# First attention: the output product in three rounded passes, with fewer slots for probabilities and z

## What was changed

z is written twice: ScalarE writes it rounded to fp32r (`z_hi`), and VectorE writes what is left (`z_lo`) from the same PSUM bank. GpSimd splits the output weights in the same way, once. The output product is then three fp32r matmuls in place of one in fp32. The next user of OUT waits for `z_lo`. The weights are first loaded into a part of V's second buffer that is not in use yet. To make room, `probs` has two slots for heads where it had four, and z five for pairs where it had eight.

```diff
-    SLOTS = 4
+    SLOTS, PROB_SLOTS, Z_SLOTS = 4, 2, 5
...
-        probs = sb("probs", [P, SLOTS, CAUSAL])
-        zT = sb("zT", [P, NPAIR, S])
+        probs = sb("probs", [P, PROB_SLOTS, CAUSAL])
+        z_hi, z_lo = (sb(n, [P, Z_SLOTS, S], F32R) for n in ("z_hi", "z_lo"))
+        wo_hi, wo_lo = (sb(n, [P, NPAIR, D], F32R) for n in ("wo_hi", "wo_lo"))
...
+            pool.wait_ge(bias_added, TT)
+            pool.tensor_copy(wo_hi[:, :, :], wo).then_inc(wo_split, 1)
+            pool.wait_ge(wo_split, 1)
+            pool.tensor_tensor(wo_lo[:, :, :], wo, wo_hi[:, :, :].bitcast(F32), ALU.subtract).then_inc(wo_split, 1)
+            pool.wait_ge(wo_split, 2)
...
-                if n >= SLOTS:
-                    dve.wait_ge(z_psum, (n - SLOTS) // 2 + 1)
-                dve.tensor_copy(probs[:, n % SLOTS, 1024:CAUSAL], ps[:, TURNED + 1024:TURNED + CAUSAL]).then_inc(taken_2, 1)
+                if n >= PROB_SLOTS:
+                    dve.wait_ge(z_psum, (n - PROB_SLOTS) // 2 + 1)
+                dve.tensor_copy(probs[:, n % PROB_SLOTS, 1024:CAUSAL], ps[:, TURNED + 1024:TURNED + CAUSAL]).then_inc(taken_2, 1)
...
+            def z_low(p):
+
+                dve.wait_ge(z_hi_ready, p + 1)
+                if p >= Z_SLOTS:
+                    dve.wait_ge(out_psum, 2 * ((p - Z_SLOTS) // QUAD + 1))
+                dve.scalar_tensor_tensor(out=z_lo[:, p % Z_SLOTS, :], in0=ps[:, OUT:OUT + S],
+                                         scalar=bv[:, p % NPAIR:p % NPAIR + 1], in1=z_hi[:, p % Z_SLOTS, :].bitcast(F32),
+                                         op0=ALU.add, op1=ALU.subtract).then_inc(z_lo_ready, 1)
...
+                if pair_of(n) is not None:
+                    z_low(pair_of(n))
                 for place in (FIRST, SECOND):
                     if out_part(n, place):
                         add_out(*out_part(n, place))
...
-                if p >= NPAIR:
-                    act.wait_ge(out_psum, 4 * (p // NPAIR - 1) + 2 * (p % NPAIR // QUAD + 1))
-                act.activation(zT[:, p % NPAIR, :], ps[:, OUT:OUT + S], ACT.Identity,
-                               bias=bv[:, p % NPAIR:p % NPAIR + 1]).then_inc(z_ready, 1)
+                if p >= Z_SLOTS:
+                    act.wait_ge(out_psum, 2 * ((p - Z_SLOTS) // QUAD + 1))
+                act.activation(z_hi[:, p % Z_SLOTS, :], ps[:, OUT:OUT + S], ACT.Identity,
+                               bias=bv[:, p % NPAIR:p % NPAIR + 1]).then_inc(z_hi_ready, 1)
...
-                pe.wait_ge(z_ready, NPAIR * i + QUAD * (quad + 1))
+                pe.wait_ge(z_hi_ready, NPAIR * i + QUAD * (quad + 1))
+                pe.wait_ge(z_lo_ready, NPAIR * i + QUAD * (quad + 1))
+                parts = ((z_hi, wo_hi[:, :, :]), (z_lo, wo_hi[:, :, :]), (z_hi, wo_lo[:, :, :]))
                 for p in range(QUAD * quad, QUAD * (quad + 1)):
                     for t in (0, 1):
-                        q0 = (2 * half + t) * P
-                        mm = pe.matmul(ps[:, OUT + t * D:OUT + (t + 1) * D], zT[:, p, q0:q0 + P], wo[:, p, :],
-                                       start=(p == QUAD * quad and t == 0), stop=(p == QUAD * (quad + 1) - 1 and t == 1))
+                        q0, slot = (2 * half + t) * P, (NPAIR * i + p) % Z_SLOTS
+                        for k, (z, w) in enumerate(parts):
+                            mm = pe.matmul(ps[:, OUT + t * D:OUT + (t + 1) * D], z[:, slot, q0:q0 + P], w[:, p, :],
+                                           start=(p == QUAD * quad and t == 0 and k == 0),
+                                           stop=(p == QUAD * (quad + 1) - 1 and t == 1 and k == 2))
...
                         weigh_v(pair_of(n))
-                        out_taken = (z_ready, pair_of(n) + 1)
+                        out_taken = (z_lo_ready, pair_of(n) + 1)
```

More of the change, by code:

```diff
@@ L205, in phase_l0_attention @@
         wq, wk, wv = (sb(n, [P, DC, H * DH0], BF16) for n in ("wq", "wk", "wv"))
-        wo = sb("wo", [P, NPAIR, D])
         bq, bk, bv = (sb(n, [P, NPAIR]) for n in ("bq", "bk", "bv"))
@@ L222, in phase_l0_attention @@
         row_probs = sb("row_probs", [P, 2, CAUSAL])
-        probs = sb("probs", [P, SLOTS, CAUSAL])
-        zT = sb("zT", [P, NPAIR, S])
+        probs = sb("probs", [P, PROB_SLOTS, CAUSAL])
+        z_hi, z_lo = (sb(n, [P, Z_SLOTS, S], F32R) for n in ("z_hi", "z_lo"))
+        wo_hi, wo_lo = (sb(n, [P, NPAIR, D], F32R) for n in ("wo_hi", "wo_lo"))
         WN = DC * H * DH0
+        wo = V[:, 1, :, :].rearrange("p t n -> p (t n)")[:, WN:2 * WN].rearrange("p (g m) -> p g m", m=D)
         stages = V[:, 1, :, :].rearrange("p t n -> p (t n)")[:, 0:WN], probs[:, :, :].rearrange("p s n -> p (s n)")[:, 0:WN]
@@ L245, in phase_l0_attention @@
         turned_013, turned_2, taken_013, taken_2 = (sem(n) for n in ("turned_013", "turned_2", "taken_013", "taken_2"))
-        z_psum, z_ready = sem("z_psum"), sem("z_ready")
+        z_psum, z_hi_ready, z_lo_ready, wo_split = (sem(n) for n in ("z_psum", "z_hi_ready", "z_lo_ready", "wo_split"))
         out_psum, bias_added, x_done = sem("out_psum"), sem("bias_added"), sem("x_done")
@@ L361, in _ @@
             pool.dma_start(bo[:, :], b_O.partition_broadcast(P)).then_inc(wts_ld, 16)
-            pool.dma_start(wo[:, :, :], W_O.rearrange("(g e) d m -> (e d) g m", e=2)).then_inc(wts_ld, 16)
+            pool.dma_start(wo, W_O.rearrange("(g e) d m -> (e d) g m", e=2)).then_inc(wts_ld, 16)
             pool.memset(minus_half[:, :], -0.5).then_inc(tables_ready, 1)
@@ L592, in take_v @@
                 at = TURNED + 512 * (u % 2) if i == 0 else OUT
+                if (i, u) == (1, 0):
+                    act.wait_ge(wo_split, 2)
                 act.activation(V[:, i % 2, u // 2, u % 2 * 512:(u % 2 + 1) * 512], ps[:, at:at + 512], ACT.Copy
@@ L626, in take_turned @@
                 act.wait_ge(turned_013, n + 1)
-                if n >= SLOTS:
-                    act.wait_ge(z_psum, (n - SLOTS) // 2 + 1)
-                act.activation(probs[:, n % SLOTS, 0:1024], ps[:, TURNED:TURNED + 1024], ACT.Copy
+                if n >= PROB_SLOTS:
+                    act.wait_ge(z_psum, (n - PROB_SLOTS) // 2 + 1)
+                act.activation(probs[:, n % PROB_SLOTS, 0:1024], ps[:, TURNED:TURNED + 1024], ACT.Copy
                                ).then_inc(taken_013, 1)
@@ L770, in weigh_v @@
                                        V[:, i % 2, kb, m % H * DH0:(m % H + 1) * DH0],
-                                       probs[:, m % SLOTS, COLS_AT[kb]:COLS_AT[kb] + S - kb * P],
+                                       probs[:, m % PROB_SLOTS, COLS_AT[kb]:COLS_AT[kb] + S - kb * P],
                                        start=(kb == 0), stop=(kb == TT - 1))
@@ L775, in project_out @@
             def project_out(i, quad, half):
-                pe.wait_ge(z_ready, NPAIR * i + QUAD * (quad + 1))
+                pe.wait_ge(z_hi_ready, NPAIR * i + QUAD * (quad + 1))
+                pe.wait_ge(z_lo_ready, NPAIR * i + QUAD * (quad + 1))
+                if (i, quad, half) == (0, 0, 0):
+                    pe.wait_ge(wo_split, 2)
+                parts = ((z_hi, wo_hi[:, :, :]), (z_lo, wo_hi[:, :, :]), (z_hi, wo_lo[:, :, :]))
                 for p in range(QUAD * quad, QUAD * (quad + 1)):
                     for t in (0, 1):
-                        q0 = (2 * half + t) * P
-                        mm = pe.matmul(ps[:, OUT + t * D:OUT + (t + 1) * D], zT[:, p, q0:q0 + P], wo[:, p, :],
-                                       start=(p == QUAD * quad and t == 0), stop=(p == QUAD * (quad + 1) - 1 and t == 1))
+                        q0, slot = (2 * half + t) * P, (NPAIR * i + p) % Z_SLOTS
[3 more added lines that the diff above has]
+                                           stop=(p == QUAD * (quad + 1) - 1 and t == 1 and k == 2))
                 mm.then_inc(out_psum, 1)
```

## The computation

```python
def _L0_xattn_ref(query_input, key_input, value_input, W_Q, W_K, W_V, W_O, b_Q, b_K, b_V, b_O):
    q = jnp.einsum('bpm,hmd->bphd', fp8_round(query_input), fp8_round(W_Q)) + b_Q
    k = jnp.einsum('bpm,hmd->bphd', fp8_round(key_input), fp8_round(W_K)) + b_K
    v = jnp.einsum('bpm,hmd->bphd', fp8_round(value_input), fp8_round(W_V)) + b_V
    scores = jnp.einsum('bqhd,bkhd->bhqk', q, k) / attn_scale
    scores = jnp.where(causal[None, None], scores, jnp.float32(IGNORE))
    pattern = jax.nn.softmax(scores, axis=-1)
    z = jnp.einsum('bkhd,bhqk->bqhd', v, pattern)
    return jnp.einsum('bqhd,hdm->bqm', z, W_O) + b_O
...
    x = x + _L0_xattn_ref(_layernorm(x, axis=-1), ctx_1024, ctx_1024, ...)
    x = x + _L0_ffn_ref(_layernorm(x, axis=-1), L0_ffn_rhs)
    x = x + _L1_xattn_ref(_layernorm(x, axis=-1), ctx_1024, ctx_1024, ...)
    x = x + _L1_ffn_ref(_layernorm(x, axis=-1), ...)
    return x
```

## Baseline

| what | before |
|---|---|
| median of 3 runs | 2642.3 us (2639.18 to 2643.52) |
| the profiled execution | 2644.62 us, span 2642.8 us |
| TensorE busy | 2300.2 us (87%) |
| VectorE busy | 1887.9 us (71%) |
| ScalarE busy | 1499.1 us (57%) |
| GpSimd busy | 918.6 us (35%) |
| first attention's loop | about 50 to 830 us of the span |

### Its profile

The page is one execution under the profiler, slowest core; times in us unless marked ns, Lnnn a source line. Parts: engine busy times, 40 slices in busy tenths (PEclk is TensorE's granted clock), DMA queues, the critical chain, the costliest instruction groups (busy, mean ns, idle before and its releaser), DMA issues. The chain is left out here.

```text
span 2642.8 us, 45987 instructions
## 1 busy us (share of the span) xinstructions
PE 2300.2 (87%) x15521; PEld 1560.4 (59%) x15589; DVE 1887.9 (71%) x3594; ACT 1499.1 (57%) x2725; POOL 918.6 (35%) x1003
## 2 busy tenths in 40 slices
PE   2899999999996785999999588799997589999998
PEld 1677777777774553333333244455554478888886
DVE  7877887787774885888888377677774556666664
ACT  2777777676772342777777211466664444545443
POOL 3555455555542112011111111123334134445453
PEclk8999999999998987899999698899998689999999
DMA  7444444443442774333332023322220444445442
GB/s 177 104 87 99 94 91 100 93 101 84 90 96 55 244 250 165 111 116 98 98 98 71 22 75 95 98 72 68 75 67 26 127 134 151 147 142 151 143 147 49
DMA packets 219415, 284.94 MB, mean 108 GB/s; under 512 B 53535, under 2 KB 131616, under 8 KB 219200
## 3 DMA queue, kind: packets, MB, share of 16 engines
q1 hardware_dynamic: 203520, 248.30, 34.4%
q0 software_dynamic: 15680, 33.88, 5.2%
HBM read 156.15 MB, written 64.55 MB: 84 GB/s over the span
## 5 line engine op out<-in xcount | busy, mean ns | idle before, releaser
L386 POOL TENSOR_SCALAR l_row_probs<-l_row_probs,l_sums_inv 128x384 f32<-128x384 f32 (+2 forms) x384 | 364.9, 965 | 391.5 <-DVE l_sums_inv L509 391.5
L1130 DVE TENSOR_REDUCE l_maxes<-l_ps 128x2 fp32r<-128x1024 f32 x256 | 311.4, 1222 | 65.2 <-PE l_ps L1008 61.8
L1183 ACT ACTIVATE l_probs<-l_ps 128x1024 f32<-128x1024 f32 x256 | 258.1, 1022 | 91.8 <-PE l_ps L1047 91.4
L604 ACT ACTIVATE l_row_probs<-l_ps,l_minus_max 128x512 f32<-128x512 f32 (+3 forms) x512 | 263.4, 538 | 11.7 <-DVE l_minus_max L492 11.5
L1130 DVE TENSOR_REDUCE sa_maxes<-sa_ps 128x2 fp32r<-128x1024 f32 (+3 forms) x256 | 204.0, 821 | 80.3 <-PE sa_ps L1016 80.2
L492 DVE TENSOR_REDUCE l_minus_max<-l_ps 128x1 f32<-128x512 f32 (+3 forms) x512 | 218.3, 485 | 48.3 <-PE l_ps L742 48.3
L1183 ACT ACTIVATE sa_probs<-sa_ps 128x1024 f32<-128x1024 f32 (+1 forms) x192 | 165.8, 879 | 82.5 <-PE sa_ps L1056 82.5
L738 PE MATMUL l_ps<-l_K,l_Q 128*128 128x256 f32 (+2 forms) x512 | 205.6, 402 | 0.3 <-ACT l_row_probs L604 0.3
L756 PE MATMUL l_ps<-ident,l_row_probs 128*128 128x128 f32 x1280 | 165.3, 276 | 7.4 <-POOL l_row_probs L386 3.9
L740 PE MATMUL l_ps<-l_K,l_Q_hi 128*128 128x256 f32 (+2 forms) x512 | 167.5, 327 | 0.0
L629 ACT ACTIVATE l_probs<-l_ps 128x1024 f32<-128x1024 f32 x128 | 132.6, 1036 | 57.1 <-PE l_ps L756 57.1
(11 more groups left out here) (367 smaller groups left out, 5735.5 us busy)
## 6 DMA issues: line engine op xcount, KB each, us to landing
ex_raw<-in_L_ffn_w_dram SPq DMA_DIRECT2D x171, 256.0 KB, 3.6
l_K<-l_K_hi SPq DMA_DIRECT2D x256, 128.0 KB, 2.3
l_Q<-l_Q_hi SPq DMA_DIRECT2D x128, 128.0 KB, 2.3
l_Q<-l_Q_lo SPq DMA_DIRECT2D x128, 128.0 KB, 2.3
l_QS<-l_q SPq DMA_DIRECT2D x192, 64.0 KB, 2.2
l_KS<-l_k SPq DMA_DIRECT2D x192, 64.0 KB, 2.2
sa_QS<-sa_q SPq DMA_DIRECT2D x192, 64.0 KB, 2.2
l_v<-kv_V SPq DMA_DIRECT2D x8, 1024.0 KB, 6.6
```

Of the source, the lines that this page charges most:

```text
L386: pool.tensor_scalar(part, part, sums_inv[:, n % 2, qt:qt + 1], None, ALU.mult).then_inc(scaled, 1)
L604: act.activation(row_probs[:, n % 2, to:to + w], ps[:, at:at + w], ACT.Exp, bias=minus_max[:, n % 2, qt:qt + 1], accum_out=sums[:, n % 2, ...
L1130: dve.tensor_reduce(self.maxes[:, n % 3, slot:slot + HALF + 1:HALF], ps[:, to:to + 2 * BANK].rearrange("p (e m) -> p e m", e=2)[:, :, off: ...
L1183: act.activation(self.probs[:, n % 4, :, to:to + w], ps[:, at:at + 2 * BANK].rearrange("p (e m) -> p e m", e=2)[:, :, 0:w], ACT.Exp, scale ...
```

## Forecast, written ahead of the run

In the first attention TensorE is busy 95 of every 100 us, though it also waits for VectorE's K part. Terms: 38 + 3 - 22.5 = +18.5 us, near 2660 us; range 2638 to 2676.

## Measured

The kernel now needs 1.0% more time.

The changed kernel takes 2669.4 us (median of 4 runs, 2668.39 to 2671.17), the kernel before 2642.5 us in the same comparison: a ratio of 1.010, 95% interval 1.0086 to 1.0114. It is 26.9 us slower, at the upper side of the range of 2638 to 2676 us.

What follows compares the result with a forecast made beforehand.

Steps and rivals of the forecast that it cites:

- The wait for the low part, paid in full in 42 steps, 38 us: First attention, OUT bank's next user: TensorE waits 0.7 to 1.0 us more for z_lo; 42 x 0.9 = 38 us.
- Paid in full because scores, maxima and the K part follow in one chain: First attention: scores, maxima and K part follow the bank wait in the same chain, so all 38 us count.
- VectorE's longer queue, about 3 us: Batch preparation on VectorE, first attention: gets a few tenths later in some steps, about 3 us.
- The shorter product saves 0.70 us in all 32, 22.5 us: First attention's output product on TensorE: 3.51 us becomes 2.81, without a gap there, so all 32 save, 22.5 us.
- The split of the weights lands in idle time of GpSimd and costs nothing: One-time split of the output weights: lands in GpSimd's 36 us of idle time, with no cost in the sum.
- Two slots for probabilities cost nothing: First attention's probability slots: cost nothing, since the weighing that frees them stands before the turn that fills them.

## Looking back

### Why the prediction was right in sign and near in size, and where it missed

The main cause of the slowdown is the low part of z. It holds the PSUM bank of the output product 0.78 us longer in each pair, and in 42 steps TensorE stands waiting for that bank with all the work behind it. With the low part left out and the number and form of the matmuls kept, the kernel took 2632.5 us, against 2669.4 with it: 36.9 us. The kernel before took 2643.5. A step below is the distance from one head's widest exponential to the next head's, and a batch has 16.

- **The wait for the low part, paid in full in 42 steps, 38 us.** Right in mechanism and in count, and somewhat too large. 42 waits are in the trace. I took 0.7 to 1.0 us each, with 0.35 us for the hand-over from VectorE to TensorE, as it was behind the K part. It was 0.78 us: 0.75 of the instruction and 0.03 between ScalarE and VectorE. TensorE starts 0.06 us after VectorE's end (446.52 to 446.58), as it did after ScalarE's before (435.48 to 435.54), so that hand-over adds nothing. The 35 steps behind a V projection grew by 0.78 us each, and the seven with context transposes by 0.66 (read from the two whose clock held), 32 us in all. What brought the sum near again was the clock, and that is luck: in the step after the context transposes TensorE fell to 1.2 GHz in five batches, where it did so in two before, and each time that cost about 1.4 us here. That is some 4 us that no term of mine had.
- **Paid in full because scores, maxima and the K part follow in one chain.** Right. The steps behind a V projection went from 5.38 to 6.17 us, as much as the wait, and between 400 and 500 us TensorE is busy 90.2 of 100 us where it was busy 94.9. When the bank was released with the high part and VectorE's instruction kept, the kernel took 2645.1 us and three of these five steps in each batch were at 5.39 again.
- **VectorE's longer queue, about 3 us.** About right: between the kernel with the low part and the one without it 4.2 us lie in the two steps a batch in which nobody waits for the bank, and 1.9 us come back in the step after the first of them.
- **The shorter product saves 0.70 us in all 32, 22.5 us.** This term was mis-sized, twice. It saves 0.59 us: its 24 matmuls start every 0.122 us and take 2.92 us, where I had taken 0.117 us from the experts. And seven of the 32 save nothing: behind the second product of a batch the transposes of x wait until VectorE has added that product to X, and VectorE comes to that addition only after its K part. In the kernel before that addition ended at 418.71 us (418.02 and 0.69) and the transposes started at 418.76, so the row to see it was there. I held that TensorE runs without a gap at the product, and had looked only ahead of the product and not behind it. 25 times 0.59 is 14.8 us; with the low part left out and the split moved behind VectorE's setup, the kernel is 16.1 us faster than before, 13 to 22 by the interval.
- **The split of the weights lands in idle time of GpSimd and costs nothing.** This step failed. GpSimd was idle, as I had read, but VectorE was on the path at that moment, and the two instructions of the split held it up: one of VectorE's instructions took 3.86 us in place of 2.29, the next one 5.30 in place of 1.23. The first scores came 5.6 us later. With the split put behind VectorE's setup, and nothing else changed, the kernel took 2662.9 us in place of 2669.4.
- **Two slots for probabilities cost nothing.** Right: with the low part left out and both slot counts kept at the new, smaller numbers, no step's median is longer than before by more than 0.04 us. In the trace of the changed kernel, with the low part in it, no listed wait of ScalarE's or VectorE's copies ends with a place coming free in z or in the probabilities.

By the runs the sum is: the product -16.1, the early split 5.2, the low part 37.9 (2632.5 subtracted from 2669.4, corrected by the 1.0 us between the two medians of before). As these are differences along one path of edits, they add up to the measured 26.9 by construction, to rounding; what they tell is the share of each. Predicted were -22.5, 0 and 41. So the 8.4 us by which the forecast of 18.5 us fell short are 6.4 of the product and 5.2 of the split, less 3.1 of the low part (rounded). So the sum came as near as it did in part because the low part was put 3.1 us too dear, against 11.6 by which the product and the split were put too well. What the clock cost is read from traces and not isolated by a run of its own.

### What to carry to other kernels

When a result in PSUM gets a second reader, price the time for which the bank is held, and count the steps in which the next user stands right behind it; that the reader's engine has room says nothing. When a matmul gets shorter, look at what follows it too: if its bank must be emptied before the next user, the gain ends there. And one-time work on an idle engine is free only if no engine on the path shares something with it at that moment; it is cheap to move to where the path is elsewhere.

### What the runs showed of the hardware

- VectorE and GpSimd excluded each other on large SBUF instructions, whole ones at a time: a conversion on VectorE that takes 1.23 us beside an idle GpSimd was recorded with 5.30 us beside GpSimd's subtraction, and ended 1.09 us after it. GpSimd's subtraction was recorded with 6.43 us there and took 4.51 us once it was moved behind VectorE's setup.
- An output product in fp32 (16 records, 3.51 us) and the same in 24 fp32r matmuls of 256 columns (2.92 us) differ by only 17% at the same granted clock: three rounded passes are nearly as dear as full fp32 here.
- The granted clock of TensorE fell to 1.2 GHz in a loop in which it was busy 90 of 100 us, each of the five times at the same place of a batch, behind two waits of 1.04 and 1.12 us. The weighing of V took 3.94 us there and 2.37 elsewhere. The same two waits stand in a batch that kept its 2.4 GHz, so they alone do not decide it, and what does is not shown. The kernel before has two such drops at this place, behind waits of 0.81 and 1.12 us that it has in nearly every batch. The kernel that kept VectorE's instruction but released the bank early has five of them in its trace, and its times spread over 15 us from run to run. The Trainium skill tells of a kernel whose TensorE falls back to the slow clock at every wait for a transfer, again and again (TensorE: Matmul & The Clock Gate, section HAM oscillation — how this bites in real kernels). The trace here has a falling back once a batch in five of seven, but behind much shorter waits, for VectorE, which other batches have without it.
